# VectorE's row comparisons of a group, one slice later

**Trace summary.** One profiled execution on the slowest core, in us unless ns is written; L12 is line 12 of the kernel. 1 busy time (PEld: TensorE's weight loads), 2 busy tenths in 40 slices (PEclk: granted clock), 3 DMA queues, 4 the chain that ended last, 5 costly groups with the idle time before them and its releaser, 6 DMA issues.

```text
span 941.5 us, 14763 instructions
## 1 busy us (share of the span) xinstructions
PE 874.3 (93%) x4053; PEld 627.3 (67%) x4053; DVE 656.4 (70%) x1897; ACT 384.9 (41%) x869; POOL 418.0 (44%) x478
## 2 busy tenths in 40 slices
PE   6799998999999999996899999999999986999994
PEld 5688747874688468744666666666666655888883
DVE  5764689966897689767778888888887772444441
ACT  3422232233322332284566666767766631211210
POOL 3312334444444400003554566656666424666873
PEclk9599999999999999997799999999999997999997
DMA  9635454013311410064333334434433105654772
GB/s 266 226 133 207 165 193 160 3 34 95 93 10 24 129 67 1 11 246 138 97 106 88 106 83 139 124 104 129 113 114 106 42 24 182 205 148 94 131 117 27
DMA packets 66356, 105.40 MB, mean 112 GB/s; under 512 B 29811, under 2 KB 31107, under 8 KB 66158
## 3 DMA queue, kind: packets, MB, share of 16 engines
q0 software_dynamic: 30368, 50.69, 21.3%
q1 hardware_dynamic: 34974, 52.14, 16.9%
q10 hardware_dynamic: 944, 1.74, 0.7%
HBM read 91.63 MB, written 37.49 MB: 137 GB/s over the span
## 4 chain that ended last, share of the span: by engine, by line
PE 78%; DVE 10%; DMA 5%; issue 3%; ACT 2%; SPq 1%; POOL 1%; POOLq 0%; DVEq 0%; ACTq 0%
PE bank L821 14%; PE bank L1071 13%; PE bank L955 11%; PE bank L832 7%; PE bank L854 7%; PE bank L972 6%; PE bank L944 5%; PE bank L935 4%; PE bank L914 3%; PE bank L1061 2%; DMA up_raw<-in_up_t 2%; PE bank L965 2%; DVE rot_a L1672 1%; PE bank L800 1%; DMA kv_t<-in_kv_cache,own_cache 1%
## 5 line engine op out<-in xcount | busy, mean ns | idle before, releaser
L558 POOL DMA_INDIRECT kv_t<-kv_dram,own_new x64 | 65.7, 1027 | 141.9 <-DMA kv_dram<-kv_out 112.5
L854 PE MATMUL bank<-wqkv,x1T 128*128 128x512 f32 x256 | 112.1, 593 | 1.3 <-ACT x1T L1135 1.3
L955 PE MATMUL bank<-pT,kv_t 128*128 128x256 f32 (+1 forms) x384 | 112.1, 412 | 0.0
L541 POOL DMA_INDIRECT kv_t<-in_kv_cache,own_cache x64 | 65.7, 1026 | 82.6 <-PE bank L955 53.8
L1123 ACT ACTIVATE silu<-bank,gs 128x512 f32<-128x512 f32 x44 | 30.4, 690 | 159.6 <-PE bank L821 159.5
L1796 DVE CUSTOM_DVE_ANT_0 prob<-bank,mask 128x320 f32<-128x320 f32 x128 | 57.9, 489 | 50.4 <-PE bank L935 48.8
L854 PEld LDWEIGHTS bank<-wqkv,x1T 128*128 128x128 f32 x256 | 47.7, 190 | 57.4 <-issue 57.4
L955 PEld LDWEIGHTS bank<-pT,kv_t 128*128 128x128 f32 (+1 forms) x384 | 62.2, 187 | 28.9 <-issue 21.6
L832 PE MATMUL bank<-down_w,hdn_hi 128*128 128x512 f32 x176 | 69.8, 397 | 8.2 <-DVE hdn_lo L1572 8.2
L1300 ACT ACTIVATE zT_hi<-bank 128x512 fp32r<-128x512 f32 x44 | 26.4, 599 | 122.9 <-PE bank L1061 122.9
L1071 PE MATMUL bank<-experts_hi,zT_hi 128*128 x176 | 73.6, 418 | 0.0
(11 more groups left out here) (338 smaller groups left out, 2017.9 us busy)
## 6 DMA issues: line engine op xcount, KB each, us to landing
table_dram<-wexp POOLq DMA_DIRECT2D x16, 512.0 KB, 2.9
xr<-in_x SPq DMA_DIRECT2D x4, 1024.0 KB, 6.7
yx_dram<-x SPq DMA_DIRECT2D x16, 256.0 KB, 2.3
q_dram<-q_out SPq DMA_DIRECT2D x16, 256.0 KB, 2.1
kv_dram<-kv_out SPq DMA_DIRECT2D x16, 256.0 KB, 2.4
early_stage<-table_dram SPq DMA_DIRECT2D x8, 512.0 KB, 8.0
q_t<-q_dram SPq DMA_DIRECT2D x16, 256.0 KB, 2.7
stage<-table_dram SPq DMA_DIRECT2D x16, 256.0 KB, 3.2
```

The lines of the kernel that those rows point to most:

```text
L541: pool.indirect_dma_start(kv_t[q % KVB][:, c, :], None, kv_cache, bass.IndirectOffsetOnAxis(own_cache[:, at:at + 1], 0), bounds_check=POOL ...
L558: pool.indirect_dma_start(kv_t[q % KVB][0:rows, c, :], None, kv_dram, bass.IndirectOffsetOnAxis(own_new[0:rows, at:at + 1], 0), bounds_che ...
L854: mm = pe.matmul(bk(2 * (j % 2) + half), x1T[:, k, j * P:(j + 1) * P], wqkv[:, k, half * T:(half + 1) * T], start=(k == 0), stop=(k == KT ...
L955: mm = pe.matmul(bk(O_BANKS[q % 2])[:, gp * 2 * P:(gp + 1) * 2 * P], kv_t[q % KVB][0:rows, c, v:v + 2 * HD], pT[0:rows, n % 2, c, :, :].re ...
```

**Timings so far.**

| | us |
|---|---|
| median of 3 runs | 944.19 (943.93 to 945.83) |
| the profiled execution | 943.03 |
| its span, first to last instruction | 941.5 |
| TensorE matmuls busy (PE) | 874.3 (93%) |
| VectorE busy (DVE) | 656.4 (70%) |
| ScalarE busy (ACT) | 384.9 (41%) |
| GpSimd busy (POOL) | 418.0 (44%) |

**Reference program.**

```python
# layer 0: a matrix per sequence, then a gated feed-forward block with 1408 inner columns
h   = einsum('bct,bcd->bdt', x, cond_w[subjects])
g   = (h @ gate_w.T) * gate_s ;  u = (h @ up_w.T) * up_s
x   = x + ((silu(g) * u) @ down_w.T) * down_s
# layer 1: attention over a paged key and value cache, window of 256 keys
q, k, v = project(x); q, k = rope(rms(q)), rope(rms(k))
k_blocks[blk, :, off] = k ;  v_blocks[blk, :, off] = v      # new rows are put into the cache
k_all, v_all = k_blocks[block_tables], v_blocks[block_tables]
o   = softmax(mask(q @ k_all.T)) @ v_all @ Wo
# then two of eight experts for each token, whose matrices are W plus 4096 scattered entries
x   = x + moe(o)
```

**Change tried.** One condition in the loop over slices in VectorE's `group`:

```diff
                         if first:
                             index_work(i)
-                        elif 1 <= i <= OWN:
-                            owners(i - 1)
-                        elif i == OWN + 1:
+                        elif 2 <= i <= OWN + 1:
+                            owners(i - 2)
+                        elif i == OWN + 2:
                             own_rows()
                     low_hdn(g, IT - 1)
```

**Predicted.** TensorE waited at group starts for VectorE's `low_hdn`, stuck behind `owners(0)`: a stall of phase, not throughput. 943.03 - 8.77 (4.77 + 2.00 + 2.00) = 934.26 us, carried onto the median 935.4 us; range 933.2 to 937.8.

**Effect.** Faster: a run takes 0.89% less time than it did.

The changed kernel takes 935.51 us (median of 4 runs, 935.18 to 936.26), the kernel before 944.06 us beside it (4 runs, 943.89 to 945.83). The ratio is 0.9911, with a 95% interval of 0.9887 to 0.9935. The forecast was 935.4. The profiled execution of the changed kernel took 935.36 us, its span is 933.8 us.

A forecast was written before the change was run, and what follows sets the result against it.

The forecast's parts named there:

- The stall and its price: Starts of groups 1 to 3: TensorE's wait at `down(1)` goes, gaining 4.77 + 2.00 + 2.00 = 8.77 us.
- the waits of `down(9)`: Second-last slice of all four groups: `down(9)` waits for `low_hdn(9)`, 1.95 us in all, and this stays.
- The clock term: Behind group 1's stall: 1.76 us lost at granted clock 0.62 return; rival that the loss stays, 937.2 us, 5%.
- The margin at the start of group 1: At `down(1)` of group 1: the low part is ready 0.5 us before TensorE loads its weights.
- The lag behind `silu`: Group 1's slices: VectorE lags `silu` by about 2.0 us, works it off within five slices, waits from slice 8 on.
- The tail: `own_rows` (0.99 us) ahead of `low_hdn(10)`: margin 0.14 us for weights, price 0; rival up to 1.5 us back, 936.9 us, 13%.
- The rival that the gain is given back: Behind the groups, second-layer transfers start earlier and find something not ready: 944 us at worst, no change; 4%.
- The rival on the slower side: Groups 1 to 3: VectorE's slice becomes longer than TensorE's, 3 x 5.26 us lost, 951 us; 4%.
- The even lengths of the 24 comparisons: All 24 first comparisons lasted 810 to 827 ns beside GpSimd's additions; argued against slices stretched by GpSimd's copies.

The follow-up runs named there:

- group 1 alone: The kernel before with the shift of `owners` and `own_rows` in group 1 only; 939.56 us, ratio 0.9953.
- groups 2 and 3 alone: The kernel before with the shift of `owners` and `own_rows` in groups 2 and 3 only; 940.34 us, ratio 0.9935.
- The longer stall: The kernel before with two more comparisons ahead of `owners(0)`, full size in groups 2 and 3, a quarter in group 1; 952.98 us, ratio 1.0082.
- the longer `own_rows`: The changed kernel with one more 0.86 us comparison at the head of `own_rows` in groups 1 to 3; 937.05 us, ratio 0.9913.
- the change again: The changed kernel once more, nothing altered, timed beside the variants; 936.57 us, ratio 0.9924 against the kernel before.
- the longer slices: The changed kernel with one more 0.86 us comparison in each `owners` of groups 1 to 3; 959.42 us, ratio 1.015.

**Why the prediction was right.**

*The stall and its price.* The prediction took 8.77 us out of the three groups. The stretch is 246.3 - 237.4 = 8.9 us shorter. The remainder is in the waits of `down(9)`: 0.35 us each where they were 0.41, which I had left as they were. The experiments with group 1 alone and groups 2 and 3 alone found 4.7 and 4.3 us where the sum had 4.77 and 4.00. That the median came within 0.1 us of the forecast is luck, though: the four runs lie 1.1 us apart, and the two profiled executions differ by 943.03 - 935.36 = 7.67 us, not by 8.77.

*The clock term.* That 1.76 us followed from the idle time was an inference from one group against two. The longer stall showed it: the same loss in the two groups that had not had it. Not all of the 1.76 us is the clock's. Behind the stalls of 1.70 us, without a fall, the slice took 5.57 and 5.58 us, so 0.13 to 0.14 us come with those stalls too, and some 1.6 us with the clock.

*The margin at the start of group 1.* This step was mis-sized, though it did not change the time. Predicted was 0.5 us for the weights. The low part is usable 0.73 us after its start, at 155.84 + 0.73 = 156.57, and TensorE loads the weights at 156.64:

```profile
156.64 0.19 PEld L832 LDWEIGHTS bank<-down_w,hdn_hi 128*128 128x128 f32 x1
```

That leaves 0.07 us. The prediction took VectorE's place against `down(0)` from the trace of before as if it were fixed: `rotate(3)`'s last product began 2.79 us behind `down(0)` there (153.76 - 150.97) and begins 3.15 behind it now (154.57 - 151.42). The short wait ahead of the next instruction also grew, from 0.24 to 0.32 us. What shifted `rotate(3)` was, by the rows in the last section, a copy of GpSimd, which runs at its own time. With group 1 alone it went further, and `down(0)` itself waited (a load of its weights with 0.29 us of idleness ahead). So that `down(1)` of group 1 does not wait rests on a margin that another engine sets, and a forecast should have carried that as a bound. Missing it by a little would have cost little: in that run `down(1)` followed 5.57 us behind `down(0)`, and the gain was 4.7 us all the same. No run shows a larger miss.

*The lag behind `silu`.* It was to be worked off by slice 8. VectorE first waits for `silu` in slice 9, and then in slice 10 (0.32 and 0.38 us):

```profile
190.43 0.75 DVE L1567 SCALAR_TENSOR_TENSOR hdn<-bank,us,silu 128x512 f32<-128x512 f32 x1 [0.32 <-ACT silu L1123]
```

VectorE came 0.44 us later out of `rotate(3)` than the prediction had it, and it wins 0.45 us a slice: one slice more. The rate was right, the start was not.

*The tail.* `own_rows` takes 1.01 us (0.99 predicted), and the margin is 0.13 us for the weights by the rows and 0.19 us by the longer `own_rows` (0.14 predicted). Pricing it at nothing was right, by less than 0.2 us.

*What comes behind.* The rest of the span was 544.2 us before and 545.0 after; over all ten kernels it lies between 542.9 and 548.9 and does not follow the stretch. The rival that the gain is given back, 944 us, falls. A smaller give-back is not excluded. The expectation for the change again named as its sign that over 1 us would be missing a second time, and it was: of the 8.9 us the span shows 941.5 - 933.8 = 7.7 and then 941.5 - 934.3 = 7.2. Against it: the longer stall, which gains nothing, has a rest of 546.5 us, the traced execution of before took 943.03 us against a median of 944.06, and the medians beside each other differ by 8.55 and 8.75 us. Their intervals are some 2 us wide to either side, so that less than a microsecond stays open.

*The rival on the slower side.* It was right in mechanism and too cheap. It had 951 us at a loss of 5.26 us a group, 3.5 of lag and 1.76 of clock; by its own formula that takes (8 x 0.45 + 3.5) / 8 = 0.89 us more a slice. With 0.86 us the stretch is 20.4 us longer than that of the change, 6.8 us a group. What failed in this term was to add up the lag alone, 8 times the difference of the slices, which gives 8 x 0.41 = 3.3 us; in group 1 it was 2.16 + 3.51 = 5.67. At a group's end TensorE's slice shrinks to the 8 matmuls of `down` while VectorE's does not, and a VectorE that is behind there exposes nearly a whole slice. The even lengths of the 24 comparisons, which the prediction set against this rival, say little about GpSimd's copies of the weight table: in the trace of before the last of these ends at 150.79, and the first comparison starts at 154.29.

**What to carry to other kernels.**

On an engine that works strictly in order, put the work that another engine waits for ahead of the work that nobody waits for, at the points where phases change: the average load says nothing there (VectorE was 70% busy and still held TensorE up by 9 us). Price a wait of TensorE by the distance of the matmuls around it, not by its idle time: here 0.35 us cost 0.65, and 2.85 us cost 4.77. And where a margin is a few tenths of a microsecond, ask which engine outside the chain can move its start.

**What the runs showed of the hardware.**

**The clock and idleness.** In these slices the granted clock did not fall after 1.70 and 1.75 us of idleness of TensorE. The window behind the second, in group 2 of the kernel with group 1 alone:

```profile
254.73:260.30 5.57, 5.57 (x24) 4.61 (x25) 5.31 (x14) 0.00 (x0) 1.85 (x3) 1.00 0.37 101
```

In the 4.5 us behind the longer ones the mean granted clock was 0.66 (2.66 us idle), 0.62 (2.85), 0.65 (3.17), 0.62 (3.42, twice), and with the longer slices 0.63, 0.50 and 0.62 (3.69, 3.70 and 3.73). With the first four of these idle times the slice took 1.75 to 1.78 us more than 5.44.

**VectorE held by GpSimd.** In `rotate(3)` ahead of group 1 a VectorE instruction with two SBUF inputs took far longer than its like, and each time a copy of GpSimd was running. These are the copies of the kernel before, of the changed kernel, and of the one with group 1 alone, the last with VectorE's instruction:

```profile
149.34 1.45 POOL L2041 COPY wexp<-wT_sb 128x1024 f32<-128x1024 f32 x1 [2.56 <-DMA table_dram<-wexp]
```

```profile
150.34 1.24 POOL L2041 COPY wexp<-wT_sb 128x1024 f32<-128x1024 f32 x1 [2.41 <-DMA table_dram<-wexp]
```

```profile
149.43 1.57 POOL L2042 COPY wexp<-wT_sb 128x1024 f32<-128x1024 f32 x1 [2.44 <-DMA table_dram<-wexp]
150.39 1.42 DVE L1664 TENSOR_TENSOR raw<-raw,ssum 128x768 f32<-128x768 f32 x1
```

The copies end at 150.79, 151.58 and 151.00. The VectorE instructions end at 151.20 (`rot_a` of the earlier trace rows), 151.99 (the `rot_a` of 1.39 us above) and 151.81; they take 0.56, 0.56 and 0.96 us where nothing holds them. Counted back from their ends, they began to work at 150.64, 151.43 and 150.85: each time 0.15 us ahead of the recorded end of the copy. So VectorE stood still until the copy was all but over. The Trainium skill, SBUF — State Buffer, section "Who interferes with whom", says that such a VectorE instruction and a GpSimd instruction that reads SBUF exclude each other, in the order in which they come; the three traces agree, with 0.84, 0.83 and 0.46 us of hold. No run moved the copy on purpose, but it falls in different places, and the ten traces have 79 such cases: a VectorE instruction of layer 0, of a form that occurs 15 times or more, that started while one of these copies ran and took 0.12 to 0.85 us longer than the median of its like. Counted back from its end, each began to work 0.13 to 0.16 us ahead of the copy's recorded end. Of these 72 have two SBUF inputs (seven kinds, `low_hdn` among them). The other seven are the small `ssum` of L1644, which has one, so one input does not always spare an instruction. Instructions with one input from a bank (L1567, L1636), the reductions (L1642) and the reciprocals kept their length beside the same copies. So did two instructions with two SBUF inputs that started within 0.01 us of a copy's start; there the copy took 1.59 and 1.33 us where most take 1.04.
